# Graph network on one core: seven gather steps beside each dense block, two dense blocks fewer

## What was changed

`END` goes from 76 to 74, `WITH` (pairs of dense blocks with gather steps beside them) from 38 to 37, and `G` from 6 to 7. There are then 2 x 37 x 7 = 518 places for steps in a round; `G // 2` = 3, so the later rounds issue three fetches ahead of the wait and four behind it. Everything else follows from these three numbers.

```diff
 REGIONS = ((0, 1, 0), (2, 1, 1), (8, 2, 1), (30, 4, 1))
 FIRST = ((8, 8), (24, 4), (32, 3), (192, 2))
-END = 76
-WITH = 38
+END = 74
+WITH = 37
 WPB = P // WD
...
     HALF = HIS // 2
-    G, GW = 6, 8
+    G, GW = 7, 8
     GI = WITH
```

## The computation

```python
agg = segment_sum(x[src], dst, n); deg = segment_sum(1, dst, n)
h = relu(concat([x, agg / max(deg, 1)]) @ W_fc + b_fc) + x @ W_res + b_res
x = layernorm(x + h)
def conv(x, ...):                      # twice, relu between
    msg = x[src] @ Wm + bm + edge_attr @ We + be
    return segment_sum(msg, dst, n) + x @ Ws + bs
out = layernorm(x + conv(relu(conv(x, ...)), ...))
```

## Baseline

| what | value |
|---|---|
| time, median of 3 (lowest, highest) | 4236.4 us (4227.43, 4240.03) |
| profiled execution: its time, its span | 4224.31 us, 4222.5 us |
| busy: TensorE, VectorE, ScalarE, GpSimd | 80%, 56%, 39%, 46% |
| granted TensorE clock, mean | 0.94 |
| DMA mean | 229 GB/s |
| chain that ended last: TensorE L1053, L1076, L1045 | 45%, 10%, 4% |
| fetches for gather steps (L1213) | 1368 |

### Its profile

One profiled execution on the slowest core, in us unless ns is written; L12 is line 12 of the kernel. 1 busy time (PEld: TensorE's weight loads), 2 busy tenths in 40 slices (PEclk: granted clock), 3 DMA queues, 4 the chain that ended last, 5 costly groups with the idle time before them and its releaser, 6 DMA issues.

```text
span 4222.5 us, 116496 instructions
## 1 busy us (share of the span) xinstructions
PE 3363.6 (80%) x39555; PEld 3042.5 (72%) x39555; DVE 2355.5 (56%) x5334; ACT 1652.6 (39%) x2148; POOL 1946.6 (46%) x2297
## 2 busy tenths in 40 slices
PE   0127888889999996777777778889898688898884
PEld 0126788888888885666666778888888688888884
DVE  6268778888888885777777632222222322222224
ACT  0033457778999995777776410000000300000000
POOL 7602224445666663222222355555555655555552
PEclk9769999999999998999999999999999899999997
DMA  2451335556666664666665388888888688888884
GB/s 96 65 64 37 134 147 212 201 206 233 239 254 239 244 252 170 186 188 188 186 186 174 69 312 325 328 323 326 323 324 303 210 323 330 319 328 323 321 331 148
DMA packets 321181, 967.62 MB, mean 229 GB/s; under 512 B 145354, under 2 KB 238546, under 8 KB 262190
## 3 DMA queue, kind: packets, MB, share of 16 engines
q1 hardware_dynamic: 274338, 893.02, 59.6%
q0 software_dynamic: 46784, 73.84, 6.3%
HBM read 700.07 MB, written 269.81 MB: 230 GB/s over the span
## 4 chain that ended last, share of the span: by engine, by line
PE 63%; issue 13%; DVE 10%; POOL 4%; ACT 4%; DVEq 3%; DMA 2%; another core or an unknown queue 0%; ACTq 0%; SPq 0%; POOLq 0%
PE ps L1053 45%; PE ps L1076 10%; PE ps L1045 4%; DVE union L758 3%; DVE union L871 3%; ACT union L1363 3%; PE ps L1123 2%; POOL abuf L1163 2%; DVE abuf L882 2%; DVEq L435 1%; DVEq L882 1%; POOL union L1163 1%; ACT abuf L1345 1%; PE ps L1132 1%; POOL acc L1151 0%
## 5 line engine op out<-in xcount | busy, mean ns | idle before, releaser
L1213 POOL DMA_INDIRECT msg<-y_tab,idx x1368 | 1511.5, 1105 | 1427.0 <-ACT idx L1324 901.6
L1053 PE MATMUL ps<-union,abuf 128*128 128x192 bf16 x14896 | 1375.7, 253 | 127.5 <-issue 92.3
L1053 PEld LDWEIGHTS ps<-union,abuf 128*128 128x128 f16 x14896 | 1281.2, 101 | 191.2 <-issue 151.9
L1345 ACT ACTIVATE abuf<-ps 128x784 f16<-128x784 f32 x1216 | 997.0, 823 | 290.3 <-PE ps L1076 244.8
L758 DVE TENSOR_TENSOR union<-lane,union 128x1568 f16<-128x1568 f16 (+3 forms) x1440 | 950.9, 712 | 83.1 <-PE ps L1076 54.2
L1053 PE MATMUL ps<-early,abuf 128*128 128x195 bf16 x7546 | 860.1, 250 | 0.0
L1076 PE MATMUL ps<-union 128*128 128x392 f16 (+2 forms) x4288 | 698.5, 292 | 97.1 <-DVE union L758 61.5
L1053 PEld LDWEIGHTS ps<-early,abuf 128*128 128x128 f16 x7546 | 682.4, 100 | 101.6
L1324 ACT ACTIVATE idx<-src_g 128x6 int32 (+1 forms) x228 | 46.4, 204 | 1604.6 <-PE ps L1045 991.9
L1123 PE MATMUL ps<-union 128*64 128x128 f32 x7280 | 479.2, 278 | 173.2 <-ACT union L1363 159.7
L1123 PEld LDWEIGHTS ps<-union 128*64 128x64 f32 x7280 | 393.5, 137 | 258.9 <-DVE abuf L882 190.7
(11 more groups left out here) (227 smaller groups left out, 1227.5 us busy)
## 6 DMA issues: line engine op xcount, KB each, us to landing
abuf<-a_dram SPq DMA_DIRECT2D x304, 1568.0 KB
a_dram<-abuf SPq DMA_DIRECT2D x76, 3136.0 KB
union<-in_edge_attr_dram SPq DMA_DIRECT2D x728, 160.0 KB, 2.4
msg<-y_tab,idx POOLq DMA_INDIRECT x1368
y_tab<-union SPq DMA_DIRECT2D x28, 336.0 KB, 2.9
y_tab<-early SPq DMA_DIRECT2D x7, 682.5 KB, 9.6
abuf<-x_pad SPq DMA_DIRECT2D x7, 448.0 KB
abuf<-x_pad SPq DMA_DIRECT2D x14, 224.0 KB, 2.8
```

What stands on the lines that cost most here:

```text
L1053: last = nc.tensor.matmul(ps[:, bank, 0:3 * width_of[r]], abuf[:, buffer, hi * P:(hi + 1) * P], ycols[r][:, hi, :], start=hi == 0, stop=hi ...
L1213: pool.indirect_dma_start(msg[:, s, 0:3 * width_of[r]], None, y_tab[r], bass.IndirectOffsetOnAxis(ap=idx[:, s:s + 1], axis=0)).then_inc(ga ...
L1345: A.activation(abuf[:, j, :].rearrange("p (h w d) -> p w h d", w=WPB, d=WD) [:, w:w + 2, :, :], ps[:, w % 4:w % 4 + 2, 0:WIN].rearrange("p ...
```

## Expected

It took round 0 as bound by TensorE and the later rounds as without a single limit. Dropped blocks, added steps and shorter preparation gave 4236 - 71 + 33 - 2 = 4196 us; it predicted 4197 us, 4176 to 4221.

## On the chip

Run time went up by 8.5%.

The kernel after the change takes 4587.76 us (4569.7 to 4605.8), the kernel before, beside it in the same job, 4231.52 us (4213.21 to 4241.72): a ratio of 1.085 with an interval of 1.0822 to 1.0877. It is 8.5% slower; the forecast was 4197 us. The profiled executions span 4222.5 us before and 4564.0 us after, 341.5 us more.

A forecast was written before the change was run, and what follows sets the result against it.

The forecast's parts named there:

- Two dense blocks fewer in each round, 71.4 us, all of it on the path: All three rounds: dropping two dense blocks a round saves 2 x 14.3 + 4 x 10.7 = 71.4 us.
- A seventh step costs 0.14 us, three matmuls, on TensorE: Gather step added beside each of 74 blocks a round: three TensorE matmuls, 0.14 us, the price taken in round 0.
- The fetch may cost 0.15 us in the later rounds, from the software queue's 6.3% of the transfer engines: Later rounds: transfers may set the added step's price, at most 0.19 us a fetch, taken as 0.15 us for 148 blocks.
- The later rounds have no single limit: Two later rounds: TensorE 90% busy, transfer engines 88%, granted clock 0.95, 10.7 us a block.
- GpSimd has room: Seven fetches with pauses fit a block: 8.9 of 10.7 us in later rounds, 12.6 of 14.3 us in round 0.
- Slower if four fetches behind the half land late: Later rounds: GpSimd's waits stay long, TensorE waits 1.27 us more in 148 blocks, about 4384 us; chance of slower 0.09.
- bound by TensorE, so the step costs its matmuls: Round 0: TensorE busy all the time from 1000 to 1400 us, 14.3 us a block; an added step costs 0.14 us.

## Looking back

### Why the prediction was wrong

The prediction had the sum of what goes and what comes on TensorE right, and missed the price of the fetch.

**The main cause: a fetch by GpSimd's software queue beside a dense block costs far more than the time it shows: about 1.5 us of each block in the later rounds, where 0.15 us was forecast.** In round 0 about 180 us hang on the 74 fetches that came in with the seventh step. The kernel before with one such fetch more a block, read by nothing, took 4526.54 us against 4186.47 for the kernel before in the same job (1.081), and the changed kernel without its seventh fetch, but with all the rest of the seventh step, took 0.9909 (0.9879 to 0.9939) of the kernel before. The change as it stands measured 1.085 (1.0822 to 1.0877).

1. **"Two dense blocks fewer in each round, 71.4 us, all of it on the path": right.** At the pace of the kernel before, two blocks are 28.7 us of round 0 and 21.6 and 21.5 us of the later rounds, 71.8 us. No run took them away alone.

2. **"A seventh step costs 0.14 us, three matmuls, on TensorE": right for the step without its fetch.** With the rows of the sixth step used twice and no seventh fetch, a block from 30 on in round 0 took 14.43 us (14.33 before), a later one 10.65 and 10.67 us (10.81 and 10.77 before). By its ratio that kernel would take 0.9909 x 4231.5 = 4193 us; the forecast's sum was 4196 us. That the two come so close is in part luck: the sum has 22 us in it for fetches that this kernel does not make.

3. **"The fetch may cost 0.15 us in the later rounds, from the software queue's 6.3% of the transfer engines": the step that failed.** Measured by taking one fetch away and adding one, a later block takes 9.26 us with five fetches, 10.79 with six, and 12.2 to 12.4 with seven: about 1.5 us each, ten times the price. (The traces come from several jobs, in which the kernel before differed by 1%.) Without the change's two dropped blocks that is 148 blocks x (12.40 - 10.79) = 238 us; less the dropped blocks' 43.1 us it leaves 195 us, and the two rounds together measured 192.6 us more. The queue's share counts the time that its packets took in the transfer engines, and the cost is not there: 128 rows of 64 bytes, fetched and not used, cost as much (1.0848) as full rows (1.081), and as many full rows, the table's first 128, by ScalarE's hardware queue cost 1.0049.

4. **"The later rounds have no single limit": wrong by the counts.** They went at the pace of the fetches before the change already. A stretch of 250 us in a later round holds 139 to 145 fetches, one in about 1.77 us, whether six or seven stand beside a block: 139 in the kernel before, 141 after, 142 with the seventh fetch alone, 143 with four ahead of the half in place of three. By these counts TensorE at 90% and the transfers at 88% were both held up by the same thing. Only with five fetches does the limit move: 137 fetches, a DMA share of 0.98, and 0.9409 (0.936 to 0.9457) of the kernel's time.

5. **"GpSimd has room": its time has, the fetches have not.** 54% busy in the later rounds, it took two fills of 0.61 us a block more at 1.0025 (1.0006 to 1.0043). A fetch of 0.96 us on the same engine costs 1.5 us of every block. The busy share of the issuing engine says nothing about this price.

6. **"Slower if four fetches behind the half land late": not the way it went.** With four fetches ahead of the half and three behind the kernel took 1.083 of the time before (one run). In the later rounds of the change as it stands the last rows land 1.7 us or more ahead of TensorE's gather multiply, 6.9 us in the median. TensorE does not wait for rows there. It pauses within its matmuls, with no semaphore pending: the gaps of over 0.3 us between two matmuls of a later round sum to 36 and 39 us with five fetches, 125 and 136 with six, 223 and 226 after the change. With them go the stretches at a granted clock of 1.2 GHz, 3 to 14, 75 to 96 and 172 to 174 us of a round; the mean dense matmul of the later rounds took 247, 253 and 258 ns.

7. **Round 0, "bound by TensorE, so the step costs its matmuls": wrong in size (0.14 us a step was forecast, about 2.4 us a block came with its fetch), and only in part explained.** It grew by 145.8 us where -28.7 + 74 x 0.14 = -18 was reckoned. The fetch is the condition: without it the round took 1202.4 us, with it 1382.2, so 180 us hang on 74 fetches. The fetch alone, in the kernel before, added only 67 us (1236.4 to 1303.4). The remaining 113 us or so come where fetch and step stand together: in about every second block TensorE and ScalarE's eviction then take turns, 19 to 21.5 us to a block. It is not that the fetches come too late, though in those blocks the last rows land only 0.4 us ahead of the multiply: with the indices staged a block earlier, so that the rows were there 15 us or more ahead, the kernel took 1.1052 (1.0968 to 1.1137).

The range, 4176 to 4221 us, was drawn around a sum whose every price came from busy time, and it left out that a transfer can cost other engines time that no busy share shows. The change without its seventh fetch, 4193 us by its ratio, lies inside that range.

**What stays open.** The runs show that the cost comes with the indirect fetch by the software queue, not with its bytes, its place before or behind the half, its lateness or GpSimd's time. They do not show by which path it holds TensorE up, or what sets 1.77 us a fetch. Nor do they part the queue from the scattered rows: no run fetched consecutive rows by the software queue. Instructions that had to be loaded are not the path: from 2700 to 3500 us of the kernel after only the queue of the dense blocks and that of the fetches moved packets. A hint is that the fetches' rows were under way in 62 and 57% of the time of the pauses of its two later rounds, and in 28 and 31% of the rest; with five fetches there was little difference (47 and 52% against 46 and 44%). That is a coincidence in time and not yet a cause. What starts the slow blocks of round 0, when fetch and step are both there, was not isolated either. The Trainium skill, "SBUF — State Buffer", section "SBUF: two separate sides", has the engines' ports and the transfers' ports apart, so that a transfer does not slow an engine's access; by that rule the delay would not arise at those ports. No run here tests where it arises; that the fetch alone took the kernel from 4186.47 to 4526.54 us stands either way.

### What to carry to other kernels

Price a GpSimd indirect fetch by the loop's own pace, with one fetch added or one taken away, and not by its busy time, its bytes or its queue's share: here 0.96 us of GpSimd and at most 0.19 us of the transfer engines were 1.5 us of every block in the later rounds. A count that stays the same in a window while everything else falls (here the fetches in 250 us) can point to the limit sooner than the engine with the highest share. When TensorE's idle time reads "issue" and its clock is below full in a stretch that should be dense, ask what else is being issued there, before trading dense work for gathered work.

### What the runs showed that was not expected

- The fetches' pace is nearly constant: 139 to 145 in 250 us in all kernels with six or seven a block, with rows of 64 or of 384 bytes.
- TensorE pauses for 0.2 to 1.2 us at a time, within one row of dense matmuls, with no semaphore to wait for, and the more fetches stand beside it the more: 36 to 39 us of a later round with five, 223 to 226 us with seven.
- 128 rows more a block cost 8% when GpSimd's software queue fetched them by index, and 0.5% when ScalarE's hardware queue read the table's first 128.
- The kernel before carries this cost too: five fetches a block in place of six took 5.9% off, and the transfers then reached 0.98 of their time at 378 GB/s, against 0.88 and 324 GB/s.
- The records of TensorE can run ahead of its work, by this trace. In the kernel after the last dense matmul of a block is recorded at about 2907.5 us, and the reduction that waits for its product starts only at 2911.48, as the timeline shows:

```profile
2911.48 0.36 DVE L833 TENSOR_REDUCE part_d<-ps 128x64 f32<-128x192 f32 x1 [6.13 <-remote]
```

So a pause that the trace puts among the gather matmuls may belong to the dense ones ahead of them, and the sums of pauses are to be read by the round, not by the matmul.
